# A decoder layer: value products of four heads, masks of head pairs, fp32 cumulative sums, and another start of the expert part

**Profile.** The page is one execution under the profiler, slowest core; times in us unless marked ns, Lnnn a source line. Parts: engine busy times, 40 slices in busy tenths (PEclk is TensorE's granted clock), DMA queues, the critical chain, the costliest instruction groups (busy, mean ns, idle before and its releaser), DMA issues. The chain is left out here.

```text
span 988.4 us, 17224 instructions
## 1 busy us (share of the span) xinstructions
PE 794.5 (80%) x5646; PEld 662.0 (67%) x5647; DVE 586.2 (59%) x1144; ACT 326.4 (33%) x573; POOL 242.5 (25%) x219
## 2 busy tenths in 40 slices
PE   2678999999999999999987720699999999999400
PEld 1657586786886867868766310599999999999400
DVE  4558577677776877868765229544444444444275
ACT  3316454363544544455423310122222222222000
POOL 4001011011101111011110139967437000000285
PEclk9789896988969979799696855799999999999855
DMA  7950000000000000000000014443301111110264
GB/s 257 408 208 12 1 18 23 17 12 34 16 11 23 14 33 5 22 26 0 33 1 12 22 51 152 167 149 123 117 32 37 37 32 32 37 37 27 64 170 122
DMA packets 39503, 64.16 MB, mean 65 GB/s; under 512 B 4640, under 2 KB 24752, under 8 KB 39472
## 3 DMA queue, kind: packets, MB, share of 16 engines
q1 hardware_dynamic: 31024, 36.22, 10.6%
q0 software_dynamic: 7040, 25.30, 7.9%
q10 hardware_dynamic: 1408, 2.23, 0.6%
HBM read 33.33 MB, written 30.28 MB: 64 GB/s over the span
## 5 line engine op out<-in xcount | busy, mean ns | idle before, releaser
L1757 DVE SCALAR_TENSOR_TENSOR gated<-tanh_g,gate_ps 128x688 f32<-128x688 f32 x39 | 34.0, 871 | 97.5 <-ACT tanh_g L1675 97.5
L503 POOL DMA_INDIRECT slots_x<-x,pos x32 | 32.3, 1008 | 219.3 <-DVE pos L1005 212.0
L1675 ACT ACTIVATE tanh_g<-gate_ps 128x688 f32<-128x688 f32 x39 | 29.1, 747 | 171.8 <-PE gate_ps L1841 171.8
L1593 POOL TENSOR_TENSOR expert_lo<-raw_expert,expert_hi 128x2752 fp32r<-128x2752 f32 (+2 forms) x24 | 77.5, 3255 | 0.0
L1614 POOL DMA_INDIRECT back<-slots_y,back_row x32 | 31.1, 972 | 177.5 <-DMA slots_y<-yg 169.7
L634 ACT ACTIVATE probs<-gate_ps 128x512 f32<-128x512 f32 x64 | 38.3, 598 | 90.2 <-PE up_ps L1336 88.2
L1874 PE MATMUL bank<-expert_hi,hiddenT_hi 128*128 x234 | 66.3, 312 | 1.1 <-ACT hiddenT_hi L1679 1.1
L484 POOL TENSOR_TENSOR rstd<-vare,minus_half 128x2 f32<-128x2 f32 x8 | 5.8, 719 | 240.3 <-DVE vare L877 240.3
L852 DVE TENSOR_TENSOR masked<-mid_ps,mask 128x384 f32<-128x384 f32 x64 | 35.6, 557 | 47.2 <-PE bank L1232 44.7
L1874 PE MATMUL bank<-expert_lo,hiddenT_hi 128*128 x234 | 58.9, 281 | 0.0
L1841 PE MATMUL gate_ps<-expert_hi,xgT_hi 128*128 x156 | 54.7, 351 | 2.4 <-ACT xgT_hi L1671 1.3
(11 more groups left out here) (354 smaller groups left out, 2486.5 us busy)
## 6 DMA issues: line engine op xcount, KB each, us to landing
slots_x<-zeros SPq DMA_DIRECT2D x8, 2048.0 KB, 18.6
raw_expert<-in_L_ffn_Wg_dram POOLq DMA_DIRECT2D x8, 688.0 KB, 4.7
raw_expert<-in_L_ffn_Wu_dram POOLq DMA_DIRECT2D x8, 688.0 KB, 5.7
raw_expert<-in_L_ffn_Wd_dram POOLq DMA_DIRECT2D x8, 640.0 KB, 6.8
xg<-slots_x SPq DMA_DIRECT2D x39, 128.0 KB, 2.0
slots_y<-yg SPq DMA_DIRECT2D x39, 128.0 KB, 1.7
x_in<-in_x_dram SPq DMA_DIRECT2D x8, 256.0 KB, 2.7
x_dram<-x ACTq DMA_DIRECT2D x8, 256.0 KB, 2.0
```

The lines of the kernel that those rows point to most:

```text
L503: nc.gpsimd.indirect_dma_start(out=slots_x, out_offset=bass.IndirectOffsetOnAxis(ap=pos[:, i, k:k + 1], axis=0), in_=x2[:, i, :], in_offse ...
L1593: nc.gpsimd.tensor_tensor(expert_lo[rows, slot, part], w[rows, part], expert_hi[rows, slot, part].bitcast(F32), ALU.subtract).then_inc(exp ...
L1675: nc.scalar.activation(tanh_g[:], gate_ps[:, :, 0:HF], ACT.Tanh, scale=0.5).then_inc(tanh_g_ready, 1)
L1757: V.scalar_tensor_tensor(out=gated[:], in0=tanh_g[:], scalar=1.0, in1=gate_ps[:, :, 0:HF], op0=ALU.add, op1=ALU.mult).then_inc(gated_ready, 1)
```

**Starting point.**

| what | value |
|---|---|
| time, median of 3 (lowest to highest) | 994.14 us (991.85 to 994.59) |
| the profiled execution, its time / its span | 990.37 us / 988.4 us |
| PE / DVE / ACT / POOL busy in the span | 794.5 / 586.2 / 326.4 / 242.5 us |
| PE busy in 150 to 500 us, by windows of 50 us | 46.80 to 48.47 us, granted clock 0.80 to 0.94 |
| PE busy in 550 to 600 us / 600 to 650 us / 650 to 700 us | 16.06 / 22.44 / 50.00 us |
| granted clock, 650 to 900 us | 1.00 |
| L1719, L1731, L1732 on DVE (plan) | 9.52, 4.06, 10.27 us |
| the plan's other operations on DVE, most of them | 0.2 to 0.5 us |
| L1589 x3, `expert_hi` of one expert on POOL | 4.13 us |
| SyncE's first gather, from the plan to its issue, and to its landing | 1.7 us, 4.4 us |
| L1706, first operation of the plan / L1841, first product of the tiles | 589.87 us / 626.92 us |
| L1241 and L1347, mean weight load of one (PEld) | 0.11 us, 0.11 to 0.12 us |
| L852, `masked` of one head, 128x384 | 0.55 us |
| L578 `w_hi` on ACT / L767 `w_lo` on DVE, 128x1024 | 1.05 us / 1.22 us |

**Computes.**

```python
x = layernorm(x + flow_attention_causal(x, ...))
x = layernorm(x + cross_attention(x, ctx_512, ctx_512, ...))
x = layernorm(x + mixture_of_experts(x, ...))

# flow attention, 16 heads of 16: q = sigmoid(x Wq + bq), k likewise
sink_incoming = normal / einsum(q + EPS, cumsum(k) + EPS)
source_outgoing = normal / einsum(k + EPS, cumsum(q) + EPS)
conserved_sink = einsum(q + EPS, cumsum(k * source_outgoing) + EPS) / normal
conserved_source = einsum(k + EPS, cumsum(q * sink_incoming) + EPS) / normal
cs = exp(conserved_source); source_competition = cs / cumsum(cs) * normal
out = causal_dot_product(q * sink_incoming / normal, k, v * source_competition) * sigmoid(conserved_sink)

# cross attention, 16 heads: softmax(q k^T / 4) v, then Wo
# experts: top 2 of 8 for each of 2048 rows; h = silu(x Wg) * (x Wu), F = 688; y = h Wd
```

**Modification.** The value products run over four heads at a time (`flow_apply(b, q)`, `cross_mix(b, q)`), with rings of six buffers for `probs` and `masked` in place of four. One VectorE operation masks both heads of a pair. The second cumulative sums take `qkw` itself, as plain fp32 products against `tri` and `ones`; the rounding to `w_hi` and the subtraction for `w_lo` are gone, and one semaphore step covers both halves. The lists of calls of PE, ACT, DVE and POOL are put in another order; the PE's list of the later half of the round is shown, with cross attention's out-projection transposes moved to the start of the next round. In the expert part, weights are handled in two parts per expert with the unused rows cleared, GpSimd waits for the plan before it touches weights, expert 0's low part is taken by VectorE after the plan, the first gather does not wait for it, and the rows for the way back (`back_rows`) are worked out near the end of the tiles.

```diff
 MW = 32
 PAIRS = H // 2
+PROBS = 6
+MASKED = 6
...
-                    if h >= 4:
-                        act.wait_ge(head_mixed, count(b, H, h - 3))
-                    nc.scalar.activation(probs[:, h % 4].rearrange("p i l -> p (i l)"), bank[4 + 2 * (h % 2)][:],
+                    if h >= PROBS:
+                        act.wait_ge(head_mixed, count(b, H, h - PROBS + 1))
+                    nc.scalar.activation(probs[:, h % PROBS].rearrange("p i l -> p (i l)"), bank[4 + 2 * (h % 2)][:],
                                          ACT.Exp, scale=QK_SCALE).then_inc(probs_ready, 1)
...
-                def flow_weighted(b):
-                    dve.wait_ge(w_hi_ready, count(b, 1, 1))
-                    low_part(w_lo[:], qkw[:], w_hi[:], w_lo_ready)
...
-                def flow_mask(b, h):
-                    dve.wait_ge(score_ps, count(b, H, h + 1))
-                    if h >= 4:
-                        dve.wait_ge(head_out, count(b, H, h - 3))
-                    V.tensor_tensor(masked[:, h % 4], bank[2 + h % 2][:, 0:3 * P].rearrange("p (m l) -> p m l", m=3),
-                                    mask3[:], ALU.mult).then_inc(masked_ready, 1)
+                def flow_mask(b, p):
+                    dve.wait_ge(score_ps, count(b, H, 2 * p + 2))
+                    if 2 * p >= MASKED:
+                        dve.wait_ge(head_out, count(b, H, 2 * p - MASKED + 2))
+                    V.tensor_tensor(masked[:, 2 * p % MASKED:2 * p % MASKED + 2].rearrange("p r m l -> p r (m l)"),
+                                    low_ps[:, 2:4, 0:3 * P],
+                                    mask3[:].rearrange("p m l -> p (m l)").unsqueeze(1).to_broadcast([P, 2, 3 * P]),
+                                    ALU.mult).then_inc(masked_ready, 1)
...
                 def flow_cumulate_weighted(b):
-                    pe.wait_ge(w_lo_ready, count(b, 1, 1))
+                    pe.wait_ge(qkw_ready, count(b, NI, NI))
                     for i in range(NI):
                         for n, a in enumerate((1, 0)):
-                            last = cumulate(bank[i][:, n * D:(n + 1) * D],
-                                            lambda j: [t[:, a, j, :].rearrange("p (h d) -> p h d", d=DH)
-                                                       for t in (w_hi, w_lo)], i)
-                        last.then_inc(cum2_ready, 1)
+                            for j in range(i + 1):
+                                last = mm(bank[i][:, n * D:(n + 1) * D], (ones if j < i else tri)[:], qkw[:, a, j, :],
+                                          start=(j == 0), stop=(j == i))
+                    last.then_inc(cum2_ready, 1)
...
-                def flow_apply(b, p):
-
-                    if p == 0:
+                def flow_apply(b, q):
+
+                    if q == 0:
                         pe.wait_ge(v_comp_ready, count(b, 1, 1))
-                    for h in (2 * p, 2 * p + 1):
-                        pe.wait_ge(masked_ready, count(b, H, h + 1))
+                    for h in range(4 * q, 4 * q + 4):
+                        if h % 2 == 0:
+                            pe.wait_ge(masked_ready, count(b, PAIRS, h // 2 + 1))
                         mm(head_place((0, 1), h, 0, L), v_comp[:, h, :],
-                           masked[:, h % 4].rearrange("p m l -> p (m l)")[:, 0:L], start=True, stop=False)
-                    for h in (2 * p, 2 * p + 1):
+                           masked[:, h % MASKED].rearrange("p m l -> p (m l)")[:, 0:L], start=True, stop=False)
+                    for h in range(4 * q, 4 * q + 4):
                         mm(head_place((0, 1), h, P, L), v_comp[:, H + h, :],
-                           masked[:, h % 4].rearrange("p m l -> p (m l)")[:, L:L + P], start=False, stop=True
+                           masked[:, h % MASKED].rearrange("p m l -> p (m l)")[:, L:L + P], start=False, stop=True
                            ).then_inc(head_out, 1)
...
-                def cross_mix(b, p):
+                def cross_mix(b, q):
 
                     for j in range(NI):
-                        for h in (2 * p, 2 * p + 1):
+                        for h in range(4 * q, 4 * q + 4):
                             if j == 0:
                                 pe.wait_ge(probs_ready, count(b, H, h + 1))
-                            last = mm(head_place((5, 7), h, 0, L), xv[:, j * H + h, :], probs[:, h % 4, j, :],
+                            last = mm(head_place((5, 7), h, 0, L), xv[:, j * H + h, :], probs[:, h % PROBS, j, :],
                                       start=(j == 0), stop=(j == NI - 1))
                             if j == NI - 1:
...
                         cross_score(b - 1, 1)
+                    if 0 in lags:
+                        flow_score(b, 0)
+                    if 1 in lags:
+                        cross_score(b - 1, 2)
                         cross_mix(b - 1, 0)
-                        cross_score(b - 1, 2)
+                    if 0 in lags:
+                        flow_score(b, 1)
+                    if 1 in lags:
+                        cross_score(b - 1, 3)
+                    if 0 in lags:
+                        flow_cumulate_sources(b)
+                    if 1 in lags:
+                        cross_score(b - 1, 4)
                         cross_mix(b - 1, 1)
                     if 0 in lags:
-                        flow_score(b, 0)
-                    if 1 in lags:
-                        cross_score(b - 1, 3)
-                    if 0 in lags:
-                        flow_cumulate_sources(b)
-                        flow_score(b, 1)
+                        flow_score(b, 2)
+                        flow_apply(b, 0)
+                        flow_score(b, 3)
+                    if 1 in lags:
+                        cross_score(b - 1, 5)
+                    if 0 in lags:
+                        flow_score(b, 4)
+                        flow_apply(b, 1)
+                    if 1 in lags:
+                        cross_score(b - 1, 6)
+                    if 0 in lags:
+                        flow_score(b, 5)
                     if 1 in lags:
                         cross_mix(b - 1, 2)
-                        cross_score(b - 1, 4)
+                    if 0 in lags:
+                        flow_score(b, 6)
+                    if 1 in lags:
+                        cross_score(b - 1, 7)
+                    if 0 in lags:
+                        flow_apply(b, 2)
+                        flow_score(b, 7)
+                    if 1 in lags:
                         cross_mix(b - 1, 3)
                     if 0 in lags:
-                        flow_apply(b, 0)
-                        flow_score(b, 2)
-                    if 1 in lags:
-                        cross_score(b - 1, 5)
-                    if 0 in lags:
-                        flow_apply(b, 1)
-                        flow_score(b, 3)
-                    if 1 in lags:
-                        cross_mix(b - 1, 4)
-                    if 0 in lags:
-                        flow_apply(b, 2)
-                        flow_score(b, 4)
                         flow_apply(b, 3)
...
+                for n in range(RAW - 1):
+                    nc.gpsimd.memset(raw_expert[:, n, WE - D:WE], 0.0).then_inc(parts_cleared, 1)
+                pool.wait_ge(parts_cleared, 4 + RAW)
                 for e in range(1, RAW):
                     expert_loads(pool, e, experts_loaded[e])
-                for e in range(E):
+                pool.wait_ge(plan_ready, 1)
+                for e in range(1, E):
                     slot = e % SLOTS
                     if e >= SLOTS:
-                        if e == SLOTS:
-                            pool.wait_ge(plan_ready, 1)
                         tiles = pool.value_load(ends1[0:1, e - SLOTS:e - SLOTS + 1], min_val=1, max_val=MAX_TILES + 1)
                     pool.wait_ge(experts_loaded[e % RAW], (e // RAW + 1) * EXPERT_LOADED)
                     if e >= SLOTS:
                         pool.wait_ge(y_ps, tiles)
                     w = raw_expert[:, (RAW - 1 - e) % RAW, :]
-                    parts = ((slice(0, P), slice(WG, WD)), (slice(0, P), slice(WD, WE - D)), (slice(0, FR), slice(WE - D, WE)))
-                    for rows, part in parts:
-                        if e == 0:
-                            continue
-                        nc.gpsimd.tensor_scalar(expert_hi[rows, slot, part], w[rows, part], 1.0, 0.0, ALU.mult, ALU.add
+                    for part in EXPERT_HALVES:
+                        nc.gpsimd.tensor_scalar(expert_hi[:, slot, part], w[:, part], 1.0, 0.0, ALU.mult, ALU.add
                                                 ).then_inc(expert_hi_ready, 1)
-                    for n, (rows, part) in enumerate(parts):
-                        pool.wait_ge(expert_hi_ready, e * len(parts) + n + 1)
-                        nc.gpsimd.tensor_tensor(expert_lo[rows, slot, part], w[rows, part],
```

(97 more changed lines are left out.)

125 lines of the change are left out of this document (40 added, 85 removed).

**Forecast.** The prediction took TensorE to bound the tiles (fully busy) and keep attention 94% busy, with GpSimd holding up the expert plan. Minus 20 us at the expert start, nothing in the tiles and minus 12 in attention gave 962 us, range 940 to 981.

**Outcome.** Change in run time: -3.1%.

The changed kernel took 962.63 us, median of four runs (957.18 to 969.68), against 993.0 us for the kernel before: a ratio of 0.9688, with a 95% interval of 0.9653 to 0.9723. The profiled execution took 960.06 us, with a span of 958.3 us, 30.1 us less than the span of before.

What follows compares the result with a forecast made beforehand.

Steps and rivals of the forecast that it cites:

- Stalls of some 23 us go: Start of the expert part: once GpSimd waits for VectorE's plan, some 23 us of stalls in small plan operations go.
- About 3 us come back: Start of the expert part: expert 0's low part on VectorE, beside the first gather, costs about 3 us; net minus 20.
- The tiles stay bound by TensorE; nothing changes there.: Expert tiles after the start: TensorE is fully busy at full clock, so the change alters nothing there.
- The products save 3 us: Attention round: value products in four column groups at once, some 12 us a round, save 3 us after weight loads.
- the fp32 sums cost 1.2 to 2.6: Attention round: second cumulative sums as 12 fp32 passes instead of 12 fp32r ones add 1.2 to 2.6 us.
- the handover gives 1: Attention round: dropping the handover through ScalarE and VectorE removes about 1 us of exposed wait.
- net minus 1.5 a round and minus 12 in all: Attention part: its terms together save about 1.5 us a round, 12 us over about eight full rounds.
- wider masks: Attention round: wider masks spare VectorE about 1 us, mostly off the path.
- A full round: Attention part: taken as about eight full rounds of 58 us, with TensorE 94% busy.
- The strongest way to slower: Attention: half-clock fp32 sums and scores awaiting masks and probabilities lengthen rounds by 3.5 us, to 1,002 us; slower had chance 0.04.

**Why the time was right and the reasons were not.**

The main cause of the outcome is the expert part. With it alone changed the kernel took 940.9 us, 50 us less than before; the attention part of the change took back some 22 us of that (962.6 us in all). In its trace the expert tiles took 28.2 us less and the start of the expert part 25.8 us less, while the attention part, unchanged, took 4.2 us longer in that execution. The forecast of 962 us met the time by luck: it had minus 20 us for the start, nothing for the tiles and minus 12 us for the attention part, and the traces have minus 25.6, minus 27.8 and plus 23.3. The last two are wrong in kind; errors of minus 5.6, minus 27.8 and plus 35.3 us cancel.

- **"Stalls of some 23 us go" from the plan of tiles, which VectorE works out.** Right: the plan took 6.0 us from its first operation in place of 29.0. Its three small operations on VectorE, which had stood for 9.52, 4.06 and 10.27 us beside GpSimd's rounding and low parts, took 0.48, 0.20 and 0.17 us once GpSimd waited for the plan. That GpSimd was the cause is read from the traces; no run moved its wait alone.
- **"About 3 us come back", as expert 0's low part moves to VectorE, net minus 20.** A size was off: from the end of the plan to the first tile product there were 5.5 us after and 8.0 before, so 2.6 us more were won instead. The low part took 4.68 us beside the gather, with GpSimd idle for most of that time for want of expert 1's weights, and TensorE's first use of the gathered rows came 3.7 us after the plan where it had come 6.3 after it. From the last scatter to the first product the kernel gained 25.6 us.
- **"The tiles stay bound by TensorE; nothing changes there."** The first half was right, the second is the step that failed most. TensorE was 100% busy at full clock, which was read as a floor. But the last block of the down product had 48 rows, and weight loads started 0.32 to 0.33 us apart into and out of it against 0.12 elsewhere. With 128 rows, most of them extra zeros, a tile fell from 7.58 to 6.82 us, and the stretch of 39 tiles by 27.8 us. The changed kernel with the 48 rows put back took 987.8 us. The 80 extra rows in a product cost nothing that shows (0.12 us from start to start, like its neighbours); going from 128 rows to 48 and back did, about 0.2 us at each of four changes in a tile. The Trainium skill, page "TensorEngine Tiling (Array Packing)", section "Key Properties", says that changing the tiling mode drains TensorE. By that rule, if 48 rows are another mode than 128, the trace agrees: loads are late at the changes, and only 0.10 us apart between two products of 48 rows. No run tried another number of rows.
- **"The products save 3 us, the fp32 sums cost 1.2 to 2.6, the handover gives 1, net minus 1.5 a round and minus 12 in all."** For the products, masks and sums alone the net was near: with the engines' calls in the old order they took the kernel from 940.9 to 931.0 us, 9.9 us. Its terms were not all of that size. TensorE's work in a round fell by 3.4 us, and the changed kernel had 1.6 us less of it with fp32r sums, inside the range given for them; so the products saved about 5 us, an estimate from these two, where 3 were forecast. Against that, wider masks, called mostly off the path, cost waits: TensorE's idle time rose from 4.8 to 7.5 us a round. A full round was also longer, 62.8 us and not 58.
- **The order of calls, to which the forecast gave no term.** This is the step that turned the forecast gain of 12 us into a loss of 23. With the new order of calls around the scores and the old products in them the kernel took 961.6 us against 940.9; with the new products 962.6 against 931.0. Most of it is TensorE's clock: 25.6 us a round at 1.2 GHz where the same products had 17.6 under the old order. With the old products it was 23.4 against 20.1, with 1.0 us more of idle time. Which of the moved calls does it stays open.
- **The strongest way to slower** was a round 3.5 us longer by fp32 sums at half clock and by scores that wait for masks and probabilities. Rounds did become 2.0 us longer than before, but these two are not enough for it. With fp32r sums in their place the changed kernel took 966.5 us, no less. The waits for masks were real, 2.2 us a round more of idle time; but under the old order, with the same masks and sums, a round was 1.4 us shorter than before.

**What to carry to other kernels.**

An engine that is busy for all of a stretch at full clock can still be made faster: look at the distances between the starts of its products and of its weight loads, and where one step differs, at what differs in shape; a short last block in a row of full ones may cost more than its zeros. A change that reorders every engine's list beside its stated parts is several changes, and a square of two by two runs tells them apart where the two traces do not. Work taken off an engine whose clock moves is worth what the clock leaves of it: compare busy time times clock, and time at half clock, before counting a saving, and over several executions, as the time at half clock differs between them. A forecast that comes true in its sum is checked term by term all the same: here the sum was within 1 us and two of three terms were wrong.

**What was not expected of the hardware.**

- TensorE stayed at 1.2 GHz for 20 us at a stretch, with 19.32 us of these busy; the spell of before in the same place had 12 us, with 11.60 busy.
- Less work went with a lower clock: the changed kernel with fp32r sums had 1.6 us less work a round than with fp32 ones and 5.1 us more at half clock in the profiled executions, and a mean clock of 0.800 to 0.812 against 0.813 to 0.828 over four executions of each. The kernel was no faster for it (966.5 against 962.6 us).
- Products of 48 rows between products of 128 rows: the weight loads started 0.32 to 0.33 us apart at the changes, against 0.12 between products of 128 rows and 0.10 between two of 48. Four changes a tile made 0.77 us.
- A VectorE operation that takes 0.48 us alone lasted 9.52 us beside a row of three GpSimd instructions, and had begun 0.34 us before the first of them.
- Two pairs of heads next to each other, in different column groups, took 1.08 us for 16 passes at full clock, as four heads issued together did (1.07).
